# Padding rows from DRAM instead of GpSimd memsets, and the tap product on VectorE, in a four-layer image kernel

**Profile.** How to read it: one execution, slowest core, us unless ns; L and a number is a source line. 1 busy time by engine, 2 the same in 40 slices (tenths; PEclk the granted TensorE clock), 3 DMA queues, 4 the chain that set the end, 5 groups by cost and what they waited for, 6 DMA issues and landing times. The chain is left out here.

```text
span 1132.5 us, 48586 instructions
## 1 busy us (share of the span) xinstructions
PE 1012.8 (89%) x21310; PEld 735.7 (65%) x21310; DVE 631.6 (56%) x2172; ACT 488.9 (43%) x1518; POOL 346.4 (31%) x728
## 2 busy tenths in 40 slices
PE   2999999888888697899999999999999998887898
PEld 0999877566666475666666666666666666854556
DVE  8444563489998635444444444444554545368641
ACT  0122355377777453544444344344444444034253
POOL 7000011278888512111111111233333333124320
PEclk9999999999999898799999999999999999579999
DMA  6500000000000000000000000000000000041101
GB/s 206 136 1 1 1 1 1 2 2 2 2 3 2 1 1 1 3 5 4 5 4 4 5 4 5 4 5 5 4 5 4 4 5 5 1 63 33 33 15 42
DMA packets 13489, 17.87 MB, mean 16 GB/s; under 512 B 8873, under 2 KB 11676, under 8 KB 12926
## 3 DMA queue, kind: packets, MB, share of 16 engines
q1 hardware_dynamic: 12522, 12.49, 4.6%
q10 hardware_dynamic: 756, 2.28, 0.5%
HBM read 11.42 MB, written 1.57 MB: 11 GB/s over the span
## 5 line engine op out<-in xcount | busy, mean ns | idle before, releaser
L1010 PE MATMUL bank<-gru_wx,x_norm_t 128*16 128x96 f32 x4096 | 154.6, 248 | 0.0
L1124 DVE TENSOR_TENSOR scratch<-scratch,bank 128x96 f32<-128x96 f32 x256 | 65.1, 254 | 140.8 <-ACT scratch L1083 139.5
L1083 ACT ACTIVATE scratch<-bank 128x96 f32<-128x96 f32 x256 | 64.3, 251 | 176.4 <-PE bank L1016 176.4
L1016 PE MATMUL bank<-gru_wh,scratch 128*16 128x96 f32 x4096 | 135.9, 250 | 1.2 <-DVE scratch L1131 0.6
L1016 PE MATMUL bank<-gru_wh,work 128*16 128x96 f32 x4096 | 136.1, 249 | 0.2 <-issue 0.2
L1016 PEld LDWEIGHTS bank<-gru_wh,scratch 128*16 128x16 f32 x4096 | 74.5, 95 | 61.9 <-DVE scratch L1131 58.9
L1131 DVE TENSOR_TENSOR scratch<-bank,work 96x64 f32<-96x64 f32 x256 | 56.5, 221 | 95.0 <-PE bank L1062 95.0
L1056 PE MATMUL bank<-pick,scratch 128*32 128x64 f32 x1536 | 80.5, 231 | 27.5 <-DVE scratch L1124 18.2
L1056 PEld LDWEIGHTS bank<-pick,scratch 128*32 128x32 f32 x1536 | 39.3, 108 | 92.4 <-DVE scratch L1124 92.2
L1010 PEld LDWEIGHTS bank<-gru_wx,x_norm_t 128*16 128x16 f32 x4096 | 95.9, 97 | 0.1
L983 POOL COPY arena<-work 96x32 f32<-96x32 f32 x128 | 26.6, 208 | 223.9 <-DVE work L1135 223.9
(11 more groups left out here) (163 smaller groups left out, 2042.9 us busy)
## 6 DMA issues: line engine op xcount, KB each, us to landing
arena<-in_mix_b SPq DMA_DIRECT2D x8, 216.0 KB, 8.9
arena<-arena SPq DMA_DIRECT2D x36, 48.0 KB
arena<-in_x_nat ACTq DMA_DIRECT2D x4, 384.0 KB, 4.9
x<-in_x_win SPq DMA_DIRECT2D x1, 1536.0 KB
out_x<-x SPq DMA_DIRECT2D x8, 192.0 KB, 1.9
mix_w<-in_mix_w SPq DMA_DIRECT2D x1, 1296.0 KB, 11.9
gru_wih<-in_gru_wih SPq DMA_DIRECT2D x2, 432.0 KB
conv_k<-in_conv_k ACTq DMA_DIRECT2D x1, 672.0 KB, 7.5
```

The lines of the kernel that those rows point to most:

```text
L1010: pe.matmul(out[32 * c:32 * c + IMAGES, :], x_norm_t[:, s if c < 2 else TOK - 1 - s, :], gru_wx[:, c, gate * C:(gate + 1) * C], start=True ...
L1016: op = pe.matmul(out[32 * c:32 * c + IMAGES, :], state[:, c, :], gru_wh[:, c, gate * C:(gate + 1) * C], start=start, stop=stop, skip_group ...
L1083: act.activation(reset, R_PS, ACT.Sigmoid).then_inc(factors_ready, 1)
L1124: dve.tensor_tensor(gated, reset, N_PS, ALU.mult).then_inc(gated_ready, 1)
```

**Starting point.**

| what | value |
|---|---|
| time, median of three | 1131.88 us |
| profiled execution, its time and its span | 1134.27 us, 1132.5 us |
| busy: TensorE matmul, VectorE, ScalarE, GpSimd | 1012.8, 631.6, 488.9, 346.4 us |
| convolution block, its start and its first convolution matmul | 10.35 us, 27.59 us |
| from 40 to 110 us, TensorE busy | 70.00 of 70.00 us |
| second MLP block: statistics begin after 381 us, first transposes | 389.20 us |
| block ahead of the GRU: start, weight products on TensorE end, first transposes | 439.6, 443.7, 447.63 us |
| GRU recurrence, about | 462 to 960 us, 256 steps |
| Fourier block: start, first spectrum matmul, second group of them | 997.2, 1002.42, 1005.43 us |
| granted clock, whole span; 980 to 1010 us | 0.97; 0.57 |

**Task.**

```
x (16, 16, 16, 96)                       # images, rows, columns, channels
# layer 0: layernorm, projection to 192, 3x3 depthwise conv, four EMA scans, layernorm, projection to 96, then MLP
p = layernorm(x) @ w_in + b_in
local = depthwise_conv3x3(p, k_conv)
mixed = layernorm(0.25 * (lr + rl + tb + bt) + local)     # EMA scans of local
x = x + mixed @ w_out + b_out;  x = x + gelu(layernorm(x) @ w1 + b1) @ w2 + b2
# layer 1: 8x8 window attention, 12 heads, relative bias, then MLP
# layer 2: gated bidirectional GRUs over the 256 tokens, four chains of 256 steps each
r = sigmoid(gx_r + gh_r);  z = sigmoid(gx_z + gh_z);  n = tanh(gx_n + r * gh_n);  h = (1 - z) * n + z * h
# layer 3: layernorm, 2D real FFT, block-diagonal complex product per frequency, relu, inverse FFT, then MLP
```

**Patch.** Zero rows and rows of ones come from DRAM arrays, some as padding of the weights themselves, and no longer from GpSimd memsets in the convolution, MLP and Fourier blocks. The tap product moves to VectorE, after the rows of the second image. The pads of the Fourier stage are filled by DMA during the GRU recurrence, whose small buffers move to other columns for that. The table of Sqrt is loaded in the first block. Two small memsets stay on GpSimd ahead of the GRU.

```diff
                 for j in range(2):
                     load(act, "taps", rest[3 * MORE:PIXEL_ROWS, j, :, :], A["pixels"].rearrange("p (r c) -> p r c", c=SIDE))
+                act.preload_act_table(ACT.Sqrt)
...
-                dve.memset(proj_w[:, :, :], 0.0).then_inc(padding_clear, 1)
+                dve.memset(proj_w[:, :, :], 0.0)
                 dve.memset(zeros[:, :], 0.0)
...
+                load(sp, "out", h_cols[C:P, :, :], A["ones_row"][:, 0:2 * BANK].rearrange("p (j n) -> p j n", j=2))
...
-                load(sp, "attn", qkv_w[0:C, :], A["L1_conv_qkv_w"])
-                sp.wait_ge(padding_clear, 9)
-                load(sp, "attn", qkv_w[C:C + 1, :], A["L1_conv_qkv_b"])
+                load(sp, "attn", qkv_w[:, :], A["qkv_w"])
...
-                load(sp, "gru", gru_wx[C:C + 1, :, :], A["gru_bih"])
-                load(sp, "gru", gru_wh[0:C, :, :], A["gru_whh"].rearrange("j p g -> p j g"))
-                load(sp, "gru", gru_wh[C:C + 1, :, :], A["gru_bhh"])
+                load(sp, "gru", gru_wx[C:P, :, :], A["gru_bih"])
+                load(sp, "gru", gru_wh[:, :, :], A["gru_wh"])
+                for part in range(4):
+                    load(sp, "gru", x_norm_t[C:P, part * TOK // 4:(part + 1) * TOK // 4, :],
+                         A["ones_row"].rearrange("p (t b) -> p t b", b=IMAGES))
...
-            @block.gpsimd
-            def _(pool):
-                pool.wait_ge(loaded["conv"], counts["conv"])
-                pool.wait_ge(loaded["taps"], counts["taps"])
-
-                pool.tensor_tensor(conv_w[:, 0:6, :].rearrange("p (a r) i -> p a r i", r=3),
-                                   conv_k[:, 0:6, :].rearrange("p (a r) i -> p a r i", r=3),
-                                   conv_in[:, 0:2, None, :].broadcast_to([P, 2, 3, INNER]), ALU.mult)
-                pool.tensor_tensor(conv_w[0:PIXEL_ROWS, 6, :], conv_k[0:PIXEL_ROWS, 6, :], conv_in[0:PIXEL_ROWS, 2, :],
-                                   ALU.mult).then_inc(taps_ready, 1)
-                pool.wait_ge(taps_ready, 1)
-                for padded in (qkv_w[C:P, :], gru_wx[C:P, :, :], gru_wh[C:P, :, :], gru_z[C:P, :, :],
-                               gru_out[C:P, :, :], idft[C:P, :, :, :], h_cols[C:P, :, :], x_norm_t[C:P, :, :]):
-                    pool.memset(padded, 0.0).then_inc(padding_clear, 1)
-                pool.wait_ge(padding_clear, 9)
-                pool.memset(h_cols[C:C + 1, :, :], 1.0)
-                pool.memset(x_norm_t[C:C + 1, :, :], 1.0)
...
+                    if k == 1:
+                        dve.wait_ge(loaded["conv"], counts["conv"])
+                        dve.tensor_tensor(conv_w[:, 0:6, :].rearrange("p (a r) i -> p a r i", r=3),
+                                          conv_k[:, 0:6, :].rearrange("p (a r) i -> p a r i", r=3),
+                                          conv_in[:, 0:2, None, :].broadcast_to([P, 2, 3, INNER]), ALU.mult)
+                        dve.tensor_tensor(conv_w[0:PIXEL_ROWS, 6, :], conv_k[0:PIXEL_ROWS, 6, :], conv_in[0:PIXEL_ROWS, 2, :],
+                                          ALU.mult).then_inc(taps_ready, 1)
...
                         if k == 2:
                             pe.wait_ge(taps_ready, 1)
+                            pe.wait_ge(loaded["taps"], counts["taps"])
...
+                    if aside is not None:
+                        aside(sp).then_inc(aside_done, 16)
+                        sp.wait_ge(aside_done, 16)
...
-                    if aside is not None:
-                        aside(pool).then_inc(aside_done, 1)
-                        pool.wait_ge(aside_done, 1)
...
-        def clear_values(pool):
-
-            return pool.memset(v_exp[:, :, :], 0.0)
+        def clear_values(sp):
+
+            return sp.dma_start(v_exp[:, :, :].rearrange("p j v -> p (j v)"),
+                                bass.AP(A["blank"].tensor, 0, [[0, P], [1, 4 * 2 * PAIRS * 2 * HD]]))
...
-        def clear_spectrum(pool):
-
-            return pool.memset(spec_all[C:P, :], 0.0)
-
-        mlp("m1", 1, x, A2_G, A2_B, ("gru",), aside=clear_spectrum)
+        mlp("m1", 1, x, A2_G, A2_B, ("gru",))
...
+        cols_n = CHAINS * IMAGES
+        first_free, gates_at = FSTEP * 2 * C, 2 * FSTEP * 2 * C
+        kept_at = gates_at + 3 * C
         with nc.Block() as block:
             @block.gpsimd
             def _(pool):
 
-                pool.memset(work[:, :, :], 0.0)
-                pool.memset(scratch[:, :], 0.0)
+                pool.memset(work[:, :, first_free:first_free + cols_n], 0.0)
+                pool.memset(scratch[:, kept_at:kept_at + 2 * cols_n], 0.0)
...
-        h_t = work[:, :, 0:cols_n].rearrange("p j (c b) -> p j c b", b=IMAGES)
-        kept, less = (scratch[:, 512 + q * cols_n:512 + (q + 1) * cols_n].rearrange(natural, b=IMAGES) for q in range(2))
-        cand = scratch[0:C, 512 + 2 * cols_n:512 + 3 * cols_n].rearrange(natural, b=IMAGES)
-        reset, update, gated = (scratch[:, q * C:(q + 1) * C] for q in range(3))
+        h_t = work[:, :, first_free:first_free + cols_n].rearrange("p j (c b) -> p j c b", b=IMAGES)
+        kept, less = (scratch[:, kept_at + q * cols_n:kept_at + (q + 1) * cols_n].rearrange(natural, b=IMAGES) for q in range(2))
+        cand = scratch[0:C, kept_at + 2 * cols_n:kept_at + 3 * cols_n].rearrange(natural, b=IMAGES)
+        reset, update, gated = (scratch[:, gates_at + q * C:gates_at + (q + 1) * C] for q in range(3))
...
+        cleared = sem("gr_cleared")
+        pads = [(arena[C:P, 0:11520], 5), (scratch[C:P, 0:gates_at], 2), (work[C:P, 1, 0:first_free], 1)]
         with nc.Block() as block:
+            @block.sync
+            def _(sp):
+                for pad, parts in pads:
+                    width = pad.shape[1] // parts
+                    for q in range(parts):
+                        sp.dma_start(pad[:, q * width:(q + 1) * width], A["blank"][:, 0:width]).then_inc(cleared, 16)
+                sp.wait_ge(cleared, 16 * sum(parts for _, parts in pads))
...
-            @block.gpsimd
-            def _(pool):
-
-                for w in full_w:
-                    pool.memset(w[C:P, :, :], 0.0)
-                pool.memset(o_freq[C:P, :, :, :], 0.0)
...
+    idft = np.concatenate([idft, np.zeros((P - C,) + idft.shape[1:])])
+    ones_row = np.zeros((P - C, TOK // 4 * IMAGES))
+    ones_row[0] = 1.0
+    blank = np.zeros((P - C, 2304))
...
+    out["qkv_w"] = np.concatenate([a["L1_conv_qkv_w"], a["L1_conv_qkv_b"].reshape(1, -1), np.zeros((below, 3 * C), np.float32)])
```

More of the change, by code:

```diff
@@ L198, in build @@
         zeroed = sem("zeroed")
-        padding_clear = sem("padding_clear")
         stat_rows = sem("stat_rows")
@@ L274, in _ @@
                 load(sp, "gru", gru_in[:, :, :], A["L2_conv_w_in"][0:INNER, :].rearrange("(k p) c -> p k c", p=C))
-                load(sp, "gru", gru_z[0:C, :, :], A["gru_z"].rearrange("p (k c) -> p k c", k=2))
+                load(sp, "gru", gru_z[:, :, :], A["gru_z"].rearrange("p (k c) -> p k c", k=2))
                 load(sp, "gru", gru_out[0:C, :, :], A["gru_out"].rearrange("(k p) c -> p k c", p=C))
@@ L278, in _ @@
                     load(sp, "gru", gru_wih[:, k, :, :], A["gru_wih"][:, k * C:(k + 1) * C, :].rearrange("j p g -> p j g"))
-                load(sp, "gru", gru_wx[C:C + 1, :, :], A["gru_bih"])
-                load(sp, "gru", gru_wh[0:C, :, :], A["gru_whh"].rearrange("j p g -> p j g"))
-                load(sp, "gru", gru_wh[C:C + 1, :, :], A["gru_bhh"])
+                load(sp, "gru", gru_wx[C:P, :, :], A["gru_bih"])
[3 more added lines that the diff above has]
+                         A["ones_row"].rearrange("p (t b) -> p t b", b=IMAGES))
                 load(sp, "mix", dft[:, :, :], A["dft"])
-                load(sp, "mix", idft[0:C, :, :, :], A["idft"])
+                load(sp, "mix", idft[:, :, :, :], A["idft"])
                 load(sp, "mix", block_mask[:, :], A["block_mask"])
@@ L915, in _ @@
                 pipeline(pe, IMAGES, 2, step, turns=4)
-        cols_n = CHAINS * IMAGES
         stride = BANK // cols_n
         natural = "p (c b) -> p c b"
-        h_t = work[:, :, 0:cols_n].rearrange("p j (c b) -> p j c b", b=IMAGES)
-        kept, less = (scratch[:, 512 + q * cols_n:512 + (q + 1) * cols_n].rearrange(natural, b=IMAGES) for q in range(2))
-        cand = scratch[0:C, 512 + 2 * cols_n:512 + 3 * cols_n].rearrange(natural, b=IMAGES)
-        reset, update, gated = (scratch[:, q * C:(q + 1) * C] for q in range(3))
+        h_t = work[:, :, first_free:first_free + cols_n].rearrange("p j (c b) -> p j c b", b=IMAGES)
+        kept, less = (scratch[:, kept_at + q * cols_n:kept_at + (q + 1) * cols_n].rearrange(natural, b=IMAGES) for q in range(2))
+        cand = scratch[0:C, kept_at + 2 * cols_n:kept_at + 3 * cols_n].rearrange(natural, b=IMAGES)
+        reset, update, gated = (scratch[:, gates_at + q * C:gates_at + (q + 1) * C] for q in range(3))
         R_PS, Z_PS, N_PS = (bank[q][:, 0:C] for q in range(3))
@@ L943, in build @@
```

(23 more changed lines are left out.)

**After the run.** The edit saved 1.7% of the run time.

The changed kernel takes 1112.35 us, the median of four runs (1109.88 to 1114.1), against 1132.45 us before: a ratio of 0.9825 (95% interval 0.9808 to 0.9841), 20.1 us less. The profiled execution took 1112.74 us with a span of 1111.0 us.

A forecast was written before the change was run, and what follows sets the result against it. It took TensorE, waiting for VectorE at block heads and itself the limit afterwards, to bound the kernel. Gains of 10 + 5.1 + 4 + 2.5 = 21.6 us gave 1110.5 us, range 1105 to 1118 us.

The forecast's parts named there:

- The main cause: At the heads of blocks TensorE waits for VectorE, which is slow because GpSimd fills memory at the same time.
- Convolution block, forecast 10 us: At the block's head, the first convolution matmul moves from 27.6 to about 17.5 us, and everything after it moves too.
- its four terms: Convolution block: statistics end near 12.3 us, rows of two images 1.1 us, product some 1.6 us, seven copies 2.0 us.
- the early table: Table load in the first block: hides behind the statistics and is worth nothing more.
- Second MLP block, forecast 5.1 us: At the block's head, a small operation takes 5.35 us beside the memset and 0.24 us without: 5.1 us gained.
- Block ahead of the GRU, forecast 4 us: An operation falls from 5.93 to 0.24 us, but TensorE's weight products last until 443.7 us, so 4 us count.
- Fourier block, forecast 2.5 us: Six operations of 6.04 us fall to 0.28 us each, but clock-keeping matmuls end only at 1002.4 us: 2.5 us.
- The new transfers, forecast 0: They go out on idle queues behind the same waits and finish long before a block ends: 0.
- The strongest way to the other side: Moved buffers or transfers lengthen each of 256 recurrence steps by 0.1 us: 25.6 us more, ending at 1136 us.

**Why the prediction was right, and which of its steps missed.**

**The outcome and its cause.** The prediction was 1110.5 us, with a range of 1105 to 1118; the kernel took 1112.35 us, against 1132.45 before. The main cause is the one it named: while a GpSimd memset ran, VectorE's copies and tensor_scalar operations stood still, and TensorE waited for them at the heads of four stages. With memsets of the old sizes put back beside the copies of the convolution block, into memory that nothing reads, a copy took 3.58 us again instead of 0.28, and the ratio to the old kernel rose from 0.9825 to 0.9901, some 8.6 us, for the sake of no data at all. The waits taken away and the reordered loads are therefore not the main reason there. With the 32x6912 memset alone put back in the second MLP block the ratio was 0.989, some 7.4 us more (either difference is known to about 2.6 us; the block itself grew by 6.2 to 7.0 us). In the first MLP block, where the memset lasted 0.74 us, the change gained nothing. The memsets of the block ahead of the GRU were not put back; for that block the cause rests on the rows.

**Why it is a wait and not a slower rate.** Cut into pieces of at most 256 columns, the same idle memsets kept GpSimd busy longer, yet a copy beside them took 0.38 us, and the kernel took 1111.7 us, as without them. The page "SBUF — State Buffer" of the Trainium skill, section "SBUF: two separate sides", calls the port pair of the two engines an exclusive lock held for the whole instruction; these runs agree, with a copy that ends 0.1 to 0.2 us after a memset of 3.65 us. One case does not fit a wait for a single instruction: ahead of the GRU, before the change, two memsets of 2.98 and 3.52 us followed each other, and one VectorE operation of 0.18 us was held from 440.12 to 446.05 us, through both. Why VectorE did not get in between them stays open.

**Convolution block, forecast 10 us, measured 11.4.** The chain was counted nearly as it came: the first convolution matmul at about 17.5 us (its four terms add up to 17.0), measured 17.25, from 27.59. The other 1.0 us came in the first 26 convolution matmuls, which ran at half speed for less long, and it is not the change's: in two further kernels with this same block they ran as slowly as before, and the block took 108.1 and 108.3 us instead of 107.0. Over four kernels the gain is 10.1 to 11.4 us. The product, said to take 1.6 us on VectorE, took that (two operations, from 13.20 to 14.82 us). Moved back to GpSimd alone it put the first convolution matmul at 18.98 us, 1.7 us later, so the product's place is a small part of the 10.3. That the early table was worth nothing was not tried by itself; the rows agree to about 0.1 us, as the table load took 1.28 us from the block's start, at 10.36 us, and the statistics reach ScalarE only at 11.59 us now.

**Second MLP block, forecast 5.1 us, measured 6.9: the term was too small.** It was the difference of one VectorE operation, 5.35 to 0.24 us, and the transposes did start 4.9 us earlier in the block. But TensorE, idle for 3.49 us ahead of them, had come back at half its clock (2.4 GHz is full speed, 1.2 GHz half): before, the granted clock was 0.50 from 388 to 394 us, and the four transposes took 1.09 us; afterwards it was 1.00 and they took 0.64. With the memset put back both returned, and the block lasted 58.52 us, against 51.47. That is 2.0 us on top of the wait. In three of six kernels without this memset the clock was at half earlier, in matmuls on zeros that keep TensorE busy at the block's head, and the block took 52.3 us; the gain is then 6.1 us.

**Block ahead of the GRU, forecast 4 us, measured 2.7.** The step that TensorE's weight products would end last was right. They were priced at 4.09 us, from a stretch at full clock, and took 5.78 us, because they met a stretch at half clock. That is chance too: in four of the seven kernels with the changed block they took 4.09 us, and the block lasted 15.9 us instead of 17.6, a gain of 4.4 us. Three of these four are the ones whose second MLP block took 52.3 us, and the fourth is the one with the memset put back there: the half-clock stretch fell in one block or in the other.

**Fourier block, forecast 2.5 us, measured 4.6.** With its memsets put back alone the stretch took 81.0 us, and without them, in six kernels, 77.8 to 78.5, so the memsets are worth 2.5 to 3.2 us and the sum was near. The rest is that before, TensorE's clock also fell to 0.50 after the wait, from 1006 to 1009 us, which it did not do every time: with the memsets put back the wait of 2.78 us was followed by a clock of 1.00.

**The new transfers, forecast 0: this step failed.** The prediction said that they go out on idle queues and end long before a block does. That is so, and they still cost 3.9 to 5.1 us on the path. Eight pad transfers start at once with the recurrence, hold the DMA engines at 94.2% of their time for 10 us, and in that time not one packet of the queue q8 of instructions comes; TensorE waits 3.8 us for issue, from 449.3 to 453.1 us, and its clock is at 0.51 from 452 to 458 us. The third step took 6.36 us and the fourth 2.78, where 1.94 is usual. Sent one at a time, 12 steps apart, the same transfers left no such wait, two of the queue's packets came in the matching 10 us, and the kernel took 1107.15 us, a ratio of 0.9789 against 0.9825. From first to last step the recurrence took 496.7 us, against 500.6 to 501.8 us in six kernels with the burst. Before the change it took 498.6 us, with some slow steps of its own that are not explained here, which is why only 2.0 to 3.2 us were lost against it. That the instructions held up are TensorE's own is inferred from its wait for issue: the profile does not say whose packets q8 carries. The page "Runtime: NRT & Kernel Launch" of the Trainium skill, section "Instruction fetch mechanics", says that each engine's sequencer fetches the next 16 KiB block of instructions over a DMA queue of its own while it executes; the two packets on q8, 0.03 MB together, fit that size. That the 3.8 us are such a fetch held up is inferred: in six kernels q8's first packet came only as the burst ended, and TensorE went on 2 to 3 us later, which is not explained either.

**The strongest way to the other side** was a recurrence slower by 0.1 us in each of 256 steps, by the moved buffers or by the transfers. The usual step stayed at 1.94 us. The transfers did act, but once, at the head.

**The total.** The errors went both ways: 1.4, 1.8 and 2.1 us more than forecast in the convolution, second MLP and Fourier stages, 1.3 us less ahead of the GRU, 3.2 us lost in the recurrence, and 0.8 us in attention, which the change does not touch and where the clock fell once (0.83 from 220 to 230 us; 1.00 throughout before). That the forecast of 21.6 us meets the 21.5 us between the two profiled spans is luck as far as it is this balance. Much of the spread within stages is where the half-clock stretches happened to lie, in kernels with the same code there.

**What to carry to other kernels.**

A GpSimd memset beside VectorE's copies costs up to its whole length, whoever needs its result, so put it where VectorE has nothing on the path, let a DMA write the constant rows, or cut it into short pieces: the last cost nothing here that could be timed, though its first convolution matmul came 0.84 us later. Bulk transfers that nobody waits for are better spread out beside a dense stream of matmuls: spread out they cost nothing that could be seen, and in one burst 3.9 to 5.1 us. And an idle stretch of TensorE can cost more than its wait: look for matmuls at half clock behind it, and compare several kernels before you credit them to a change.

**What the runs showed of the hardware that was not expected.**

- Which VectorE operations are held depends on what GpSimd does. Beside a memset, tensor_tensor operations of the statistics took their usual 0.21 us (lines 102 to 104); the tensor_scalar of line 106 was the first to wait, and lines 107 and 108 ended with it. Beside GpSimd's product, which reads SBUF, the tensor_tensor of line 103 took 2.64 us when the product had started 0.07 us ahead of it; before the change, line 104 and the product started within 0.01 us of each other, and line 104 took 0.21 us. The page "SBUF — State Buffer" of the Trainium skill, section "Who interferes with whom", says that a VectorE instruction with two SBUF inputs contends with a GpSimd instruction that reads SBUF and not with one that only writes; the two measurements agree with that.
- The number of partitions of a memset matters little beside its columns: one partition by 4096 columns took 3.64 us on GpSimd, 32 partitions by 4096 took 3.65 us, and each held a copy for 3.58 us.
- 2 MB of transfers, at 94% to 98% of the DMA engines' time, stood beside a stop of TensorE of 3.8 to 4.6 us in each of six kernels, with no semaphore between them; sent one at a time they left no stop over 0.2 us.
- The granted clock does not show every slow stretch. Before the change, and in two later kernels, the first 12 convolution matmuls took 4.18 us with a granted clock of 1.00, and later groups of 12 took 2.11 us.
